# One sum row per token in HBM, and a last stage of nine groups

**Trace summary.** The page is one execution under the profiler, slowest core; times in us unless marked ns, Lnnn a source line. Parts: engine busy times, 40 slices in busy tenths (PEclk is TensorE's granted clock), DMA queues, the critical chain, the costliest instruction groups (busy, mean ns, idle before and its releaser), DMA issues.

```text
span 743.0 us, 15999 instructions
## 1 busy us (share of the span) xinstructions
PE 623.5 (84%) x3628; PEld 412.3 (55%) x3629; DVE 462.4 (62%) x1840; ACT 362.9 (49%) x1024; POOL 263.0 (35%) x420
## 2 busy tenths in 40 slices
PE   2878763599999999999999999999879999999100
PEld 1434431367667676666767666666546666666100
DVE  3689889777877877878787876846311111111394
ACT  3666454455564646556464564545424333433044
POOL 5122332242534434253342433424621111111296
PEclk9989896699999999999999999999989999999655
DMA  7988010245444453544435344443534344344883
GB/s 220 307 254 235 29 37 11 80 129 164 143 142 154 136 156 105 163 142 156 145 124 173 110 143 147 146 154 118 175 123 146 114 149 148 115 149 157 319 324 141
DMA packets 73165, 112.93 MB, mean 152 GB/s; under 512 B 39053, under 2 KB 52623, under 8 KB 73120
## 3 DMA queue, kind: packets, MB, share of 16 engines
q1 hardware_dynamic: 63024, 82.23, 34.1%
q0 software_dynamic: 10096, 30.17, 12.7%
HBM read 93.80 MB, written 20.46 MB: 154 GB/s over the span
## 4 chain that ended last, share of the span: by engine, by line
PE 64%; DVE 13%; ACT 7%; issue 6%; DMA 4%; POOL 3%; SPq 1%; POOLq 0%; ACTq 0%; DVEq 0%
PE bank L729 28%; PE bank L752 22%; PE bank L739 6%; DVE gu_w L1208 2%; PE bank L785 2%; ACT L603 2%; DMA gu_w<-in_gate_up_dram 2%; ACT work L653 1%; DVE tail_stats L1236 1%; PE bank L866 1%; DVE gu_w L1232 1%; ACT gated_hidden L603 1%; POOL dispatched L533 1%; POOL dispatched L503 1%; DMA gu_w<-expert_out 1%
## 5 line engine op out<-in xcount | busy, mean ns | idle before, releaser
L729 PE MATMUL bank<-gu_w,xT_buf 128*128 x1278 | 286.1, 360 | 8.7 <-DMA xT_buf<-dispatched 8.3
L752 PE MATMUL bank<-down_w,hT 128*128 128x256 f32 (+2 forms) x852 | 225.1, 387 | 5.8 <-issue 3.6
L1133 DVE TENSOR_TENSOR gated_hidden<-gated_hidden,bank 128x230 f32<-128x230 f32 (+1 forms) x213 | 83.4, 392 | 194.3 <-ACT gated_hidden L603 179.3
L603 ACT ACTIVATE gated_hidden<-bank 128x230 f32<-128x230 f32 (+1 forms) x213 | 77.5, 364 | 251.2 <-PE bank L729 246.1
L729 PEld LDWEIGHTS bank<-gu_w,xT_buf 128*128 128x128 bf16 x1278 | 124.6, 97 | 124.4 <-issue 12.4
L752 PEld LDWEIGHTS bank<-down_w,hT 128*128 128x128 f32 (+2 forms) x852 | 146.3, 192 | 21.4 <-issue 5.1
L493 POOL TENSOR_TENSOR pace<-half 128x1 bf16<-128x1 bf16 x103 | 22.4, 217 | 233.6 <-ACT y_buf L618 222.9
L739 PE MATMUL bank<-identf,gated_hidden 128*128 128x128 f32 (+2 forms) x426 | 82.0, 274 | 5.5 <-DVE gated_hidden L1133 5.5
L739 PEld LDWEIGHTS bank<-identf,gated_hidden 128*128 128x128 f32 (+2 forms) x426 | 56.8, 136 | 40.8 <-DVE gated_hidden L1133 10.3
L524 POOL DMA_INDIRECT expert_out<-y_buf,meta x71 | 71.8, 1011 | 13.9 <-POOL pace L493 6.4
L515 POOL TENSOR_TENSOR ln_var<-ln_mv,eps 128x2 bf16<-128x2 bf16 x48 | 9.2, 192 | 184.7 <-DVE ln_mv L959 184.7
(11 more groups left out here) (157 smaller groups left out, 784.6 us busy)
## 6 DMA issues: line engine op xcount, KB each, us to landing
down_w<-in_down_dram SPq DMA_DIRECT2D x71, 768.0 KB
gu_w<-in_gate_up_dram POOLq DMA_DIRECT2D x8, 1376.0 KB, 11.9
gu_w<-expert_out SPq DMA_DIRECT2D x16, 512.0 KB, 10.2
gu_w<-in_gate_up_dram POOLq DMA_DIRECT2D x8, 688.0 KB, 14.6
work<-in_base_dram SPq DMA_DIRECT2D x32, 128.0 KB, 3.5
out_dram<-gu_w SPq DMA_DIRECT2D x8, 512.0 KB, 2.6
xT_buf<-dispatched SPq DMA_TRANSPOSE x142
residual<-work SPq DMA_DIRECT2D x16, 128.0 KB, 1.8
```

The lines of the kernel that those rows point to most:

```text
L603: act.activation(gated[:, k, 0:w], ps_gu[k][:, 0:w], ACT.Silu).then_inc(s_gated, 1)
L729: last = pe.matmul(ps_gu[k][:, 0:w], xT_buf[:, n, q // PARTS, :], gu_w[:, bass.ds(first + q, 1), THIRD_AT[k]:THIRD_AT[k] + w] .rearrange(" ...
L752: last = pe.matmul(ps_out, hT[0:size, k, q, :], down_w[0:size, n % 2, at:at + DIM], start=(k == 0 and q == 0), stop=(k == 2 and q == 1))
L1133: dve.tensor_tensor(hidden[:, k, 0:w], gated[:, k, 0:w], ps_gu[k][:, w:2 * w], ALU.mult).then_inc(s_h, 1)
```

**Old kernel.**

| what | before |
|---|---|
| median of 3 runs | 743.5 us (743.01 to 743.53) |
| the profiled execution: its time / its span | 744.77 us / 743.0 us |
| TensorE busy (matmul) | 623.5 us, 84% |
| VectorE, ScalarE, GpSimd busy | 462.4, 362.9, 263.0 us |
| matmuls of lines 729, 752, 739 | 1278, 852, 426: 36 for each of 71 tiles |
| scatters of line 524, first and last start | 160.1 and 691.8 us |
| last stage, one VectorE group to the next | 4.46 us (710.33 to 714.79) |
| granted TensorE clock, mean | 0.928 |

**Task.**

```python
def _layernorm(x, axis=-1, eps=1e-05):
    m = jnp.mean(x, axis=axis, keepdims=True)
    v = jnp.var(x, axis=axis, keepdims=True)
    return (x - m) / jnp.sqrt(v + eps)
...
    top_v, top_i = jax.lax.top_k(logits, K)          # K = 2 of 8 experts
    probs = jax.nn.softmax(top_v.astype(jnp.float32), axis=-1)
    combine = jnp.sum(jax.nn.one_hot(top_i, E) * probs[..., None], axis=1)
    g = jnp.einsum('th,efh->etf', xf, gate_w)
    u = jnp.einsum('th,efh->etf', xf, up_w)
    y = jnp.einsum('etf,ehf->eth', jax.nn.silu(g) * u, down_w)
    out = jnp.einsum('te,eth->th', combine, y)
...
    x = x + _layernorm(attn(_layernorm(x)))
    x = x + _layernorm(ffn(_layernorm(x)))
```

**Patch.**

`expert_out` becomes `expert_sum`, with one row per token and 128 more rows that take the padding. SyncE zeroes the token rows with eight stores in round 4. Each scatter adds to the row in HBM and waits for the scatter before it to land. In the last stage there are nine groups of 2, 4, ..., 4, 2 rows per partition; one row per token is loaded, the residual rows are loaded during the last three tiles, the small operations between statistics and normalization run on GpSimd, and VectorE adds the residual, two groups behind its statistics.

```diff
+TAIL_SIZES = (2, 4, 4, 4, 4, 4, 4, 4, 2)
+TAIL_GROUPS = len(TAIL_SIZES)
...
-    expert_out = nc.dram_tensor("expert_out", [SLOTS, DIM], fp32, kind="Internal").ap()
+    expert_sum = nc.dram_tensor("expert_sum", [TOKENS + P, DIM], fp32, kind="Internal").ap()
...
+                if isinstance(i, int) and i == 4:
+                    sp.wait_ge(s_const, CONSTS)
+                    for g in range(ZERO_STORES):
+                        sp.dma_start(expert_sum[g * GROUP * P:(g + 1) * GROUP * P, :].rearrange("(p r) d -> p r d", p=P),
+                                     y_buf[:, :, :]).then_inc(s_zeroed, 16)
...
+            def load_residual(groups):
+                sp.wait_ge(s_lg_ps, BATCHES)
+                for n in range(2):
+                    sp.wait_ge(s_x1_saved[n], 16 * BATCHES // 2)
+                for g in groups:
+                    sp.dma_start(of_group(tail_x, g), tokens_of(residual, g)).then_inc(s_tx[g], 16)
...
+                    if isinstance(m, int) and n < 2:
+                        load_residual(range(n * TAIL_GROUPS // 2, (n + 1) * TAIL_GROUPS // 2))
...
-                for k in range(TOP_K):
-                    sp.dma_start(tail_y[:, g, k], eo[g, :, k]).then_inc(s_ty[g], 16)
+                sp.dma_start(of_group(tail_y, g), tokens_of(expert_sum, g)).then_inc(s_ty[g], 16)
...
+            pool.memset(y_buf[:, :, :], 0.0).then_inc(s_const, 1)
...
             def send_back(m, n):
+                if isinstance(m, int) and GROUP * m + n == 0:
+                    pool.wait_ge(s_zeroed, 16 * ZERO_STORES)
+                elif n > 0:
+                    pool.wait_ge(s_scat[n - 1], 16 * (m + 1))
+                else:
+                    pool.wait_ge(s_scat[GROUP - 1], 16 * m)
                 pool.wait_ge(s_out, GROUP * m + n + 1)
                 carry_wait(1, GROUP * m + n)
                 pool.indirect_dma_start(
-                    out=expert_out, out_offset=bass.IndirectOffsetOnAxis(ap=meta[:, n, 0:1], axis=0),
-                    in_=y_buf[:, n, :], in_offset=None,
-                    bounds_check=last_slot, oob_is_err=False).then_inc(s_scat[n], 16)
+                    out=expert_sum, out_offset=bass.IndirectOffsetOnAxis(ap=meta[:, n, 0:1], axis=0),
+                    in_=y_buf[:, n, :], in_offset=None, compute_op=ALU.add,
+                    bounds_check=last_sum, oob_is_err=True).then_inc(s_scat[n], 16)
...
             for g in range(TAIL_GROUPS):
+                r = TAIL_SIZES[g]
                 pool.wait_ge(s_tvar, g + 1)
-                pool.tensor_tensor(tail_inv[:, g % 3, :], tail_var[:, g % 3, :], minus_half[:, :], ALU.pow
-                                   ).then_inc(s_troot, 1)
-                if g >= 1:
-                    add_residual(g - 1)
-            add_residual(TAIL_GROUPS - 1)
+                if g >= 3:
+                    pool.wait_ge(s_tnorm, g - 2)
+                pool.tensor_tensor(tail_var[:, g % 3, 0:r], tail_mv[:, g % 3, 0:r, 1], tail_eps[:, 0:r], ALU.add
+                                   ).then_inc(s_tvar_eps, 1)
+                pool.tensor_tensor(tail_less[:, g % 3, 0:r], tail_mv[:, g % 3, 0:r, 0], minus_one[:, 0:r], ALU.mult
+                                   ).then_inc(s_tless, 1)
+                pool.wait_ge(s_tvar_eps, g + 1)
+                pool.tensor_tensor(tail_inv[:, g % 3, 0:r], tail_var[:, g % 3, 0:r], minus_half[:, 0:r], ALU.pow
+                                   ).then_inc(s_troot, 1)
+                pool.wait_ge(s_troot, g + 1)
+                pool.wait_ge(s_tless, g + 1)
+                pool.tensor_tensor(tail_shift[:, g % 3, 0:r], tail_less[:, g % 3, 0:r], tail_inv[:, g % 3, 0:r],
+                                   ALU.mult).then_inc(s_tshift, 1)
...
-            def sums(g):
-                dve.wait_ge(s_ty[g], 32)
-                y0 = tail_y[:, g, 0].rearrange("p r d -> p (r d)")
-                link(dve.tensor_tensor(y0, y0, tail_y[:, g, 1].rearrange("p r d -> p (r d)"), ALU.add))
...
+            def statistics(g):
+                dve.wait_ge(s_ty[g], 16)
...
+            def add_residual(g):
+                dve.wait_ge(s_tx[g], 16)
+                dve.wait_ge(s_tnorm, g + 1)
+                z = of_group(tail_y, g)
+                dve.tensor_tensor(z, z, of_group(tail_x, g), ALU.add).then_inc(s_tdone, 1)
+
+            for g in range(TAIL_GROUPS + 2):
                 if g < TAIL_GROUPS:
-                    sums(g)
-                if g >= 1:
-                    shift(g - 1)
+                    statistics(g)
+                if g >= 2:
+                    add_residual(g - 2)
```

More of the change, by code:

```diff
@@ L18 @@
 ROW_WORDS = DIM // 2 + 2
-NOWHERE = 1 << 20
 THIRDS = (230, 230, FFN - 460)
@@ L26 @@
 TAIL_ROWS = 4
-TAIL_GROUPS = TOKENS // (P * TAIL_ROWS)
+TAIL_SIZES = (2, 4, 4, 4, 4, 4, 4, 4, 2)
+TAIL_GROUPS = len(TAIL_SIZES)
+TAIL_AT = tuple(sum(TAIL_SIZES[:g]) for g in range(TAIL_GROUPS))
+ALL_ROWS = TOKENS // P
+assert sum(TAIL_SIZES) == ALL_ROWS and max(TAIL_SIZES) == TAIL_ROWS
 GROUP, LAGS = 4, 3
+ZERO_STORES = TOKENS // (GROUP * P)
 ROUNDS = BATCHES + LAGS
@@ L100, in build @@
         minus_half = sb("minus_half", [P, TAIL_ROWS], fp32)
+        tail_eps = sb("tail_eps", [P, TAIL_ROWS], fp32)
+        minus_one = sb("minus_one", [P, TAIL_ROWS], fp32)
+        tail_less = sb("tail_less", [P, 3, TAIL_ROWS], fp32)
         tail_var = sb("tail_var", [P, 3, TAIL_ROWS], fp32)
@@ L180, in rows, with of_group, tokens_of @@
             return ap.rearrange("p (t d) -> p t d", t=ROW_TILES)
-        TW = TAIL_ROWS * DIM
         over = gu_w[:, :, :].rearrange("p a n -> p (a n)")
[L185 to L188, removed]
+        tail_y = over[:, 0:ALL_ROWS * 2 * DIM].bitcast(fp32)
+        tail_x = work[:, 0:ALL_ROWS * DIM]
+        def of_group(ap, g):
+            return ap[:, TAIL_AT[g] * DIM:(TAIL_AT[g] + TAIL_SIZES[g]) * DIM]
+        def tokens_of(ap, g):
+            return ap[TAIL_AT[g] * P:(TAIL_AT[g] + TAIL_SIZES[g]) * P, :].rearrange("(p r) d -> p (r d)", p=P)
         bank = [pb(f"bank{n}") for n in range(8)]
@@ L255, in build @@
         s_out_ps, s_out = sem("s_out_ps"), sem("s_out")
+        s_zeroed = sem("s_zeroed")
         s_scat = [sem(f"s_scat{n}") for n in range(GROUP)]
@@ L259, in build @@
         c_tail = sem("c_tail")
-        s_tshift, s_tnorm, s_tdone = sem("s_tshift"), sem("s_tnorm"), sem("s_tdone")
+        s_tshift, s_tnorm, s_tvar_eps = sem("s_tshift"), sem("s_tnorm"), sem("s_tvar_eps")
+        s_tless = sem("s_tless")
+        s_tdone = sem("s_tdone")
         s_stored = sem("s_stored")
@@ L419, in group_ @@
                     load_down(m, n, rest_tiles[0:1, 1, bass.ds(at, 1)])
+                    if isinstance(m, int) and n < 2:
+                        load_residual(range(n * TAIL_GROUPS // 2, (n + 1) * TAIL_GROUPS // 2))
             rest_groups(sp, group_)
-            tok = residual.rearrange("(g p r) d -> g p r d", p=P, r=TAIL_ROWS)
-            eo = expert_out.rearrange("(k g p r) d -> g p k r d", k=TOP_K, p=P, r=TAIL_ROWS)
-            of = out.rearrange("(g p r) d -> g p r d", p=P, r=TAIL_ROWS)
             sp.wait_ge(s_gu, 3 * MOE_TILES)
[L427 to L430, removed]
             for n in range(GROUP):
@@ L433, in _ @@
             for g in range(TAIL_GROUPS):
-                for k in range(TOP_K):
-                    sp.dma_start(tail_y[:, g, k], eo[g, :, k]).then_inc(s_ty[g], 16)
+                sp.dma_start(of_group(tail_y, g), tokens_of(expert_sum, g)).then_inc(s_ty[g], 16)
             for g in range(TAIL_GROUPS):
                 sp.wait_ge(s_tdone, g + 1)
-                sp.dma_start(of[g], tail_y[:, g, 0]).then_inc(s_stored, 16)
+                sp.dma_start(tokens_of(out, g), of_group(tail_y, g)).then_inc(s_stored, 16)
             sp.wait_ge(s_stored, 16 * TAIL_GROUPS)
@@ L447, in _ @@
             pool.memset(minus_half[:, :], -0.5).then_inc(s_const, 1)
+            pool.memset(tail_eps[:, :], EPS).then_inc(s_const, 1)
+            pool.memset(minus_one[:, :], -1.0).then_inc(s_const, 1)
             pool.memset(ident[:, :], 0.0).then_inc(s_ident, 1)
@@ L461, in _ @@
                                pattern=[[1, EXPERTS], [-1, EXPERTS]], channel_multiplier=0).then_inc(s_const, 1)
-            pool.memset(pad_row[:, DIM // 2:DIM // 2 + 1], NOWHERE).then_inc(s_const, 1)
+            pool.iota(pad_row[:, DIM // 2:DIM // 2 + 1], pattern=[[0, 1]], base=TOKENS, channel_multiplier=1
+                      ).then_inc(s_const, 1)
+            pool.memset(y_buf[:, :, :], 0.0).then_inc(s_const, 1)
             pool.memset(count[:, 0, :], 0.0).then_inc(s_const, 1)
-            pool.iota(dest[:, :, :], pattern=[[P, ROW_TILES], [TOKENS, TOP_K]], base=0,
+            pool.iota(dest[:, :, :], pattern=[[P, ROW_TILES], [0, TOP_K]], base=0,
                       channel_multiplier=1).then_inc(s_const, 1)
@@ L486, in _ @@
             pool.dma_start(dispatched[DUMMY_ROW:DUMMY_ROW + P, :], pad_row[:, :]).then_inc(s_pad_sent, 16)
```

(34 more changed lines are left out.)

**After the run.**

| what | before | after |
|---|---|---|
| median, same sessions, 17 runs each | 744.42 us (742.11 to 748.66) | 747.37 us (744.24 to 750.64) |
| the profiled execution: its time / its span | 744.77 / 743.0 us | 746.63 / 744.8 us |
| last `y_buf` written by ScalarE (start) | 690.92 us | 706.92 us |
| from there to the end of the span | 52.1 us | 37.9 us |

A forecast was written before the change was run, and what follows sets the result against it. TensorE was taken to set the pace until the last expert tile, then the loop between VectorE and GpSimd. A last stage starting near 699 us and taking 30 to 31 us gave 730 us, range 725 to 738.

The forecast's parts named there:

- The last stage: After the last tile: 30 to 31 us from the first statistics to the end, where 43.7 passed before.
- a group of four rows: Last stage: 1.40 + 0.38 + 1.22 + 0.1 of gaps = 3.1 us instead of 4.46; 25 us for all rows.
- the slower last landing: After the last tile: only the last scatter's landing is exposed, some 1.5 us.
- the smaller first load: Last stage, first group: 256 KB instead of 1 MB; issue to first sum about 3 us instead of 4.7.
- zeroing 4 MB: Zeroing the sum's rows in HBM: falls into a stretch of low traffic; no time was given for it.
- the memset of 0.94 us: At the start of the kernel: the larger memset may cost 1 us.
- The landing of an adding scatter: In the tiles: estimated at 4 to 5 us, against 2.7 for a plain one, plus 1.2 us of GpSimd work.
- the slower scatter fits within a tile: In the tiles, about 6.6 us each: landing plus GpSimd work fits, so the chain of scatters should stay hidden.
- The strongest way to a slower end: In the tiles: landing about 7 us, 8.2 us a tile, 42 us over 70 tiles, near 772; slower 0.10.

**Why the prediction was wrong.**

The forecast was 730 us (725 to 738), faster; measured were 747.37 us against 744.42, slower by 0.36%.

**What held.** The last stage was forecast to take 30 to 31 us from its first statistics to the end, instead of 43.7; it took 30.2. (The 43.7 count from the sum that VectorE made first; from the first statistics they were 42.5.) That the sum comes out so close is partly luck: a group of four rows was put at 3.1 us and took 2.83, some 1.9 us less over seven groups, but VectorE waited 1.5 us for the rows of the second and third group, which the sum had left out. From the last `y_buf` write, which ends the tiles, to the issue of the loads 5.2 us passed instead of 3.7, which is the 1.5 us that were allowed for the slower last landing, and from there to VectorE's first instruction 2.5 instead of 4.7: the smaller first load paid for it, as forecast. No cost shows of zeroing 4 MB, nor of the memset of 0.94 us: the first scatter starts at 160.1 us before and 160.0 after. The landing of an adding scatter was estimated at 4 to 5 us; the median was 3.9.

**What failed.** It is the sentence that the slower scatter fits within a tile, so that it stays hidden and only the last landing is exposed. It put the price that the tiles pay at nothing; they paid 16.0 us, and so the last stage, which was to start near 699 us, started at 714.6. The prediction compared the landing with the pace of the tiles, as if the next scatter were the only one to wait for it. SyncE, which issues its loads in program order, waits for it too. It issues the slots and the transposed rows of tile j+1 only when the scatter of tile j-3 has landed, and the down weights of tile j, which need nothing from that scatter, stand behind them. The trace of the kernel before shows this second wait: 89.9 us in 35 places, which hardly held TensorE up. In one round of that kernel the weights had, by an estimate, about 1.1 us to spare. The scatter's landing rose from 2.7 to 3.9 us in the median, and to 6.2 us in one place; in that one round the weights went out 1.78 us later, and TensorE stood still. TensorE's waits for down weights rose from 1.2 to 9.9 us and those for rows from 8.3 to 11.6. The two rises are 12.0 of the 16.0 us by which the last tile was pushed back (690.9 to 706.9); the other 4.0 us are not told apart by single waits, but they went with the rest when the loads no longer stood behind the wait. That ate the 14.2 us that the last stage won.

**How it was shown.** With the scatters writing instead of adding, so that of a token's two results only the later stays, and all else as changed, the time was 731.54 us and the last tile was back at 692.65: the addition is what the tiles pay for. With the additions kept, but the rows and the down weights issued ahead of the wait, the time was 727.76 us and the last tile at 686.3, although scatters now took 4.6 us to land: the price is paid through that wait. That is 17.3 us less than the kernel before, measured beside it at 745.03. The kernel before with the same order of loads took 738.93 us, so 6.1 of the 17.3 us are a gain that the old kernel could have had too; the remaining 11.2 us are what the change is worth once neither rows nor down weights stand behind the landing.

**The rivals.** The strongest way to a slower end was given as scatters that land after 7 us and set the pace one after another, at 772 us. That was the wrong way: the landing's median was 3.9 us, and with the waits between the scatters taken out (each choice with a row of its own, the padding dropped, the second choice left out of the sum) the last tile came at 704.0 us, 2.9 us earlier, and the time was 742.51 us, 4.9 less. Slower weight transfers were not it either: the packets of a load of down weights spread over 3.03 us in the median, against 2.99. The down weights alone, moved ahead of the rows, gave 741.22 us: that ended the waits for down weights, but the rows were still held by the scatter and TensorE waited 21.8 us for them. In the kernel before this half step lost 1.7 us: its writing scatters landed after 4.0 us in place of 2.7, and in one place a landing of 5.6 us held the rows back for 2.6.

The wait between the scatters cannot simply be left out. The Trainium skill, "DMA: Bandwidth & Descriptors", section "Rules for kernel authors", says that nothing holds the bytes between the read and the write of an accumulating DMA, and that the earlier one's semaphore has to be waited for. No run here tried two unordered additions to one row; the run without waits gave each choice a row of its own.

**What to carry to other kernels.**

Before a transfer is made slower, list everyone who waits for its landing, and for each of them what stands behind it in an in-order queue: it is the slack of what stands behind the wait that counts, not the pace of the loop. Let a queue wait late, and let only the transfer that needs the wait stand behind it: here the 1 KB of slots and routing weights needed it, and the rows and the 768 KB of down weights did not. Check an expected gain in one stage by a mark between the stages, as the last `y_buf` write is here; the total alone would have told of a change that does next to nothing.

**What the runs showed of the hardware.**

An adding scatter of 128 rows of 1 KB held GpSimd for 1.58 us, a writing one for 1.00 (1.01 with the addition alone taken out). Its landing changes with the order of the other loads as well as with the addition (medians in us, writing and adding): 2.7 and 3.9 in the order of the kernels before and after, 4.0 and 4.3 with the down weights issued ahead of the rows, 3.8 and 4.6 with rows and down weights issued ahead of the wait. Why the order matters no run here shows. The packets of an adding scatter are smaller and more. The software queue of the kernel before, of the one after, and of the changed kernel with writing scatters, each from its page (packets, MB, share of 16 engines):

```profile
q0 software_dynamic: 10096, 30.17, 12.7%
```

```profile
q0 software_dynamic: 16912, 31.08, 19.9%
```

```profile
q0 software_dynamic: 10096, 31.08, 13.4%
```

The bytes of the last two are equal, and so are the bytes that their profiles give as read from HBM (89.60 MB): whatever an addition reads of the rows that it adds to shows in neither count. The addition shows in the number of packets and in their time.

VectorE's full-width addition holds up a small operation of GpSimd. In the last stage after:

```profile
723.02 1.19 DVE L1281 TENSOR_TENSOR gu_w<-gu_w,work 128x1024 f32<-128x1024 f32 x1
723.19 1.09 POOL L610 TENSOR_TENSOR tail_var<-tail_mv,tail_eps 128x4 f32<-128x4 f32 x1 [0.36 <-DVE tail_mv L1274]
...
724.23 0.20 POOL L612 TENSOR_TENSOR tail_less<-tail_mv,minus_one 128x4 f32<-128x4 f32 x1
```

GpSimd's addition of 128x4 numbers takes 1.09 us and ends 0.07 us behind VectorE's; the multiplication of as many numbers right after it takes 0.20. The Trainium skill, "SBUF — State Buffer", section "Who interferes with whom", tells of one pair of ports that the two engines share under an exclusive lock; the trace agrees, with these 0.9 us by which the addition is longer.
